# A decoder layer on one core: both halves of the state-space layer in one pass of each stage

## The edit

The inputs stage is called once and has 16 bodies (m), body m doing group m % 8 of half m // 8. The second half's x is loaded, normalised and turned into a second pair x_hi, x_lo between bodies 0 and 5, and its step sizes and sums are computed in bodies 6 to 9. TensorE turns these tiles into banks that the products C.B also use, with a wait for the copies out of them in each body from 2 on. The second half's x parts are stored to memory. The state-space stage is called once and has 16 rounds (g); round 8 is the first of the second half. For it the parts are loaded over those of the first half, chunk by chunk, at steps (7, 7) and (8, 4); acc is stored and loaded anew at steps (8, 5), (8, 6), (9, 1) and (9, 2). The products in on-chip memory are exchanged at rounds 4, 8 and 12 (before: at 4 in each half). All loops of these two stages are written out.

```diff
-def state_inputs(nc, sh, half):
+def state_inputs(nc, sh):
...
+    M = 2 * G
     CS_W = HALF + HALF // 2
+    TURN, STEPS, TURN_DT, SUMS, COLUMNS = range(2, 6), 6, 7, 8, 9
...
+        x_hi, x_lo = sb("x_hi", [P, KT, HALF], F32R), sb("x_lo", [P, KT, HALF], F32R)
...
+        prepare = [Prepare(sh, sb, 0, pin, rows, xn, sh.x_hi, sh.x_lo),
+                   Prepare(sh, sb, 1, prod[0:2], rows, xn, x_hi, x_lo)]
+        xs = [(sh.x_hi, sh.x_lo), (x_hi, x_lo)]
...
+                for m in range(3):
+                    load(m)
+                prepare[1].load(sp, prepare[0].xn_ok)
+                load(3)
+
+                sp.dma_start(sh.acc[:, :, :], sh.d_x.rearrange("(n p) e -> p n e", p=P)[:, 0:HT, :]).then_inc(
+                    acc_ld, 16)
+                store_sums(0)
+                store(0)
+                for m in range(4, M):
+                    load(m)
+                    if m == TURN[-1] + 3:
+                        sp.wait_ge(prepare[1].lo_ok, HT)
+                        for i, part in enumerate((x_hi, x_lo)):
+                            sp.dma_start(sh.d_xs[i], part[:, :, :].bitcast(F32)).then_inc(x_st, 16)
...
+                def beside(m, c):
+                    if (m, c) == (0, 1):
+                        turn_dt(0)
+                    if (m, c) == (0, 2):
+                        sums(0)
+                    if (m, c) == (1, 1):
+                        columns(0)
...
+                    if m >= 2 and c == 0:
+
+                        pe.wait_ge(out_ok, 4 * (m - 1))
+                    if m in TURN and c == 0:
+                        for t in range(2 * (m - TURN[0]), 2 * (m - TURN[0]) + 2):
+                            prepare[1].turn(pe, t)
+                    if m in TURN and c == 2:
+                        pe.wait_ge(prepare[1].lo_ok, 2 * (m - TURN[0]) + 2)
+                    if m == STEPS and c == 0:
+                        steps(1)
+                    if m == STEPS and c == 2:
+                        pe.wait_ge(z_ok, 2 * NQ)
+                    if m == TURN_DT and c == 1:
+                        turn_dt(1)
+                    if m == TURN_DT and c == 2:
+                        pe.wait_ge(dta_ok, 4)
+                    if m == SUMS and c == 0:
+                        sums(1)
+                    if m == SUMS and c == 2:
+                        pe.wait_ge(cs_ok, 6)
+                    if m == COLUMNS and c == 0:
+                        columns(1)
+                    if m == COLUMNS and c == 2:
+                        pe.wait_ge(col_ok, 4)
...
+                for m in range(M):
+                    r = m % 2
+                    for c in range(NC):
+                        i, q = c // NQ, c % NQ
+                        if q == 0:
+                            pe.wait_ge(w_lo_ok, 2 * m + i + 1)
+                        after(pe, conv_ok, 3 * (NC * (m - 1) + c + 1))
+                        in_proj(pe, pin[c], w_hi[:, r, i, :, :], w_lo[:, r, i, :, :], *xs[m // G], q).then_inc(in_ok, 1)
+                        beside(m, c)
+                        if c == 2 and m:
+                            products(m - 1)
+                products(M - 1)
...
+                        if c == 0 and m in TURN:
+                            for t in range(2 * (m - TURN[0]), 2 * (m - TURN[0]) + 2):
+                                prepare[1].high(act, t)
+                        if c == 1 and m == SUMS:
+                            copy_sums(1)
+                        if c == NC - 1 and m:
+                            for b in range(4):
+                                copy(m - 1, b)
+                        if c == NC - 1 and m == 0:
+                            copy_sums(0)
+                        if c == NC - 1 and m == STEPS:
+                            softplus(1)
...
+                        if m < 2 and c == NC - 1:
+                            prepare[1].statistics(dve, m)
+                        t = 2 * (m - TURN[0])
+                        if m in TURN and c == 0:
+                            for i in range(2):
+                                prepare[1].low(dve, t + i)
+                        if (m == TURN[0] - 1 and c == NC - 1) or (m in TURN[:-1] and c == 1):
+                            for i in range(2):
+                                prepare[1].normalise(dve, t + 2 + i)
+                        if m == STEPS and c == 0:
+                            add_bias(1)
+                        if m == TURN_DT and c == 0:
+                            steps(1)
+                        if m == TURN_DT and c == 1:
+                            decay(1)
+                        if m == COLUMNS and c == 1:
+                            columns(1)
+                gated(M - 1, NC - 1)
...
-def state_space(nc, sh, half):
+def state_space(nc, sh):
...
+    R = 2 * G
...
+            return HPG * (g % G) + s % HPG
...
+            return g // G * HT + s // HPG * NT
...
+                def load_parts(q):
+
+                    sp.wait_ge(gate_ok, NS * (G - 1) + HPG * (q + 1))
+                    t = slice(q * CHUNK, (q + 1) * CHUNK)
+                    for i, part in enumerate((sh.x_hi, sh.x_lo)):
+                        sp.dma_start(part[:, :, t].bitcast(F32), sh.d_xs[i, :, :, t]).then_inc(x_part_ld[q], 16)
+
+                def store_rows(q):
+                    sp.wait_ge(acc_ok, NT * (NQ * (G - 1) + q + 1))
+                    sp.dma_start(sh.d_x1[q * CHUNK:(q + 1) * CHUNK, :].rearrange("(t p) e -> p t e", p=P),
+                                 sh.acc[:, q * NT:(q + 1) * NT, :]).then_inc(x1_st[q], 16)
+
+                def load_rows(q):
+                    sp.wait_ge(x1_st[q], 16)
+                    at = HALF + q * CHUNK
+                    sp.dma_start(sh.acc[:, q * NT:(q + 1) * NT, :],
+                                 sh.d_x[at:at + CHUNK, :].rearrange("(t p) e -> p t e", p=P)).then_inc(acc_ld[q], 16)
+
+                BETWEEN = {(G - 1, 7): (load_parts, 0), (G, 4): (load_parts, 1), (G, 5): (store_rows, 0),
+                           (G, 6): (load_rows, 0), (G + 1, 1): (store_rows, 1), (G + 1, 2): (load_rows, 1)}
...
+                    if (g, s) in BETWEEN:
+                        act_on, q = BETWEEN[g, s]
+                        act_on(q)
...
-                walk(sp, step, NS, G, 0, swap=SWAP)
+                straight(step, NS, R, 0)
...
+                        if g == G and s % HPG == 0:
+                            pe.wait_ge(x_part_ld[q], 32)
...
+                    if i == 0 and u // NQ == G:
+                        dve.wait_ge(acc_ld[q], 16)
...
-            for half in range(2):
-                phase(state_inputs, half)
-                phase(state_space, half)
...
+            phase(state_inputs)
+            phase(state_space)
             phase(cross_attention)
```

More of the change, by code:

```diff
@@ L120, in load @@
             t = self.half * HT + 2 * i
+            if free:
+                sp.wait_ge(free, 2 * i + 2)
             sp.dma_start(self.x[:, 2 * i:2 * i + 2, :], xv[:, t:t + 2, :]).then_inc(self.x_ld[i], 16)
[L123 to L157, removed]
@@ new lines, in statistics @@
+    def statistics(self, dve, i):
+        half_tiles = range(i * HT // 2, (i + 1) * HT // 2)
+        for t in half_tiles:
+            dve.wait_ge(self.x_ld[t // 2], 16)
+            dve.bn_stats(self.stats[:, t, :], self.x[:, t, :]).then_inc(self.stat_ok, 1)
+        for t in half_tiles:
+            dve.wait_ge(self.stat_ok, t + 1)
+            dve.bn_aggr(self.mv[:, t, :], self.stats[:, t, :]).then_inc(self.mv_ok, 1)
+        dve.wait_ge(self.mv_ok, half_tiles[-1] + 1)
+        t = slice(half_tiles[0], half_tiles[-1] + 1)
+        dve.tensor_scalar(self.vare[:, t], self.mv[:, t, 1], LN_EPS, None, ALU.add).then_inc(self.vare_ok, 1)
@@ L177, in in_proj, with turn @@
-def in_proj(pe, bank, w_hi, w_lo, sh, q):
+                          self.x_hi[:, :, t * P:(t + 1) * P].bitcast(F32), ALU.subtract).then_inc(self.lo_ok, 1)
+    def turn(self, pe, t):
+        pe.wait_ge(self.xn_ok, t + 1)
+        after(pe, self.lo_ok, t - self.ring + 1)
+        for k in range(KT):
+            mm = pe.transpose(self.turned[t % self.ring][:, k * P:(k + 1) * P],
+                              self.xn[:, t % 2, k * P:(k + 1) * P], self.sh.ident[:, :])
+        mm.then_inc(self.turn_ok, 1)
@@ L290, in _ @@
                 sp.dma_start(alog[:, :], sh.d_alog.partition_broadcast(P)).then_inc(par_ld, 16)
[L291 to L311, removed]
+                for m in range(3):
[12 more added lines that the diff above has]
+                            sp.dma_start(sh.d_xs[i], part[:, :, :].bitcast(F32)).then_inc(x_st, 16)
+                    if m == SUMS + 3:
+                        store_sums(1)
+                    store(m - 3)
+                for m in range(M - 3, M):
+                    store(m)
                 for r in range(2):
-                    sp.wait_ge(cbt_st[r], 16 * G // 2)
-                sp.wait_ge(cs_st, 16)
+                    sp.wait_ge(cbt_st[r], 16 * M // 2)
```

(168 more changed lines are left out.)

368 lines of the change are left out of this document (135 added, 233 removed).

## The computation

```python
# x: (8, 256, 512) f32, worked on as 2048 tokens of 512; H, P, N, G, K = 32, 128, 128, 8, 4
proj = layernorm(x) @ in_proj_w.T
gate, hbc, dt = split(proj, [4096, 4096 + 6144])
hbc = silu(causal_depthwise_conv(hbc, conv_w, 4 taps) + conv_b)
hs, B, C = split(hbc, [4096, 4096 + 1024])      # 32 heads of 128; B, C in 8 groups of 128
dt = softplus(dt + dt_bias)
A_bt = -exp(A_log) * dt
# per sequence of 256 and head, in chunks of 64:
Y = einsum over (C_l . B_s) * exp(segsum(A_bt)) * (hs_s * dt_s)  +  carried states  +  D * hs
h = groupnorm(Y * silu(gate))                   # 8 groups of 512
x = x + (norm_w * h) @ out_proj_w.T
x = x + cross_attention(layernorm(x), ctx, ctx)
x = x + experts_ffn(layernorm(x))
```

## Where the time went without the edit

| before | us |
|---|---|
| median of 3 runs (lowest, highest) | 2224.56 (2220.9, 2225.03) |
| profiled execution, its own time | 2223.91 |
| its span | 2221.8 |
| TensorE busy | 2040.2 (92%) |
| VectorE busy | 1477.7 (67%) |
| ScalarE busy | 1262.1 (57%) |
| GpSimd busy | 883.0 (40%) |
| a waiting TensorE, 190 to 835, in all (state space, first half) | 12.2 |
| the last TensorE wait of the first inputs stage, for VectorE (at 149.7) | 6.58 |
| TensorE from 867 to 893 (inputs, second half: turns and step sizes): busy | 19.92 |
| VectorE from 53 to 151 (bodies of the first half): busy | 84.92 of 98.00 |
| DMA from 42 to 53 (load of acc, 2 MB, among others): GB/s | 219 |

### One profiled run, no edit

How to read it: one execution, slowest core, us unless ns; L and a number is a source line. 1 busy time by engine, 2 the same in 40 slices (tenths; PEclk the granted TensorE clock), 3 DMA queues, 4 the chain that set the end, 5 groups by cost and what they waited for, 6 DMA issues and landing times. The chain is left out here.

```text
span 2221.8 us, 32144 instructions
## 1 busy us (share of the span) xinstructions
PE 2040.2 (92%) x9864; PEld 1550.3 (70%) x9864; DVE 1477.7 (67%) x2206; ACT 1262.1 (57%) x2501; POOL 883.0 (40%) x694
## 2 busy tenths in 40 slices
PE   6977999999999996995999999999997799996898
PEld 4866788888888884784888888788886333331677
DVE  5875776776776764783867767767764777761653
ACT  3545665665665661553756656656653477774432
POOL 1333543543543532232535435435434123321542
PEclk9998999999999997997999999999999699998899
DMA  3224221222221203224212213312212778762523
GB/s 119 73 78 145 76 72 42 75 85 78 80 74 42 76 29 106 74 89 157 81 53 62 76 51 97 95 54 61 75 49 80 194 205 230 215 178 71 164 88 102
DMA packets 196075, 213.94 MB, mean 96 GB/s; under 512 B 18576, under 2 KB 125200, under 8 KB 195984
## 3 DMA queue, kind: packets, MB, share of 16 engines
q1 hardware_dynamic: 195552, 212.05, 31.9%
q10 hardware_dynamic: 432, 0.79, 0.2%
HBM read 172.42 MB, written 40.37 MB: 96 GB/s over the span
## 5 line engine op out<-in xcount | busy, mean ns | idle before, releaser
L1004 DVE SCALAR_TENSOR_TENSOR s_cb<-s_b_hs,convp,s_cb 128x510 f32<-128x510 f32 (+2 forms) x384 | 286.7, 747 | 358.1 <-ACT s_cb L883 340.3
L954 POOL TENSOR_TENSOR s_h_lo<-s_hf,s_h_hi 128x512 fp32r<-128x512 f32 x128 | 170.5, 1332 | 401.3 <-ACT s_h_hi L892 400.5
L883 ACT ACTIVATE s_cb<-s_b_hs,convp 128x512 f32<-128x512 f32 x128 | 99.4, 776 | 301.2 <-PE s_b_hs L182 300.5
L939 POOL TENSOR_TENSOR s_w_lo<-s_raw,s_w_hi 128x512 fp32r<-128x512 f32 x128 | 194.3, 1539 | 171.2 <-ACT s_w_hi L850 170.9
L1540 DVE TENSOR_REDUCE x_mx<-x_b_s 128x1 f32<-128x512 f32 x256 | 168.4, 686 | 87.1 <-PE x_b_s L1371 86.6
L869 ACT ACTIVATE s_lm<-s_csl,cs 128x128 f32<-128x128 f32 x512 | 200.0, 391 | 0.0
L1475 ACT ACTIVATE x_pt<-x_b_t 128x512 f32<-128x512 f32 x256 | 148.6, 597 | 76.0 <-PE x_b_t L1384 72.1
L182 PE MATMUL s_b_hs<-x_hi,s_w_hi 128*128 128x512 f32 x512 | 141.9, 400 | 34.3 <-POOL s_w_lo L939 28.8
L525 DVE SCALAR_TENSOR_TENSOR b_cb<-b_pin,convp,b_cb 128x510 f32<-128x510 f32 (+2 forms) x192 | 142.8, 745 | 38.1 <-ACT b_cb L465 28.4
L785 PE MATMUL s_b_out<-s_o_hi,s_h_hi 128*128 128x512 f32 x496 | 146.8, 418 | 13.8 <-DVE acc L992 13.8
L826 PE MATMUL s_b_y<-s_lm,s_xt 128*128 128x256 f32 x512 | 152.3, 379 | 0.0
(11 more groups left out here) (200 smaller groups left out, 4759.0 us busy)
## 6 DMA issues: line engine op xcount, KB each, us to landing
s_raw<-in_winT SPq DMA_DIRECT2D x128, 256.0 KB, 4.1
s_csl<-decay_rows SPq DMA_DIRECT2D x128, 256.0 KB, 3.6
s_raw<-in_woutT SPq DMA_DIRECT2D x64, 256.0 KB, 4.0
cbt_rows<-b_cbt SPq DMA_DIRECT2D x16, 768.0 KB, 3.5
s_cbt<-cbt_rows SPq DMA_DIRECT2D x32, 384.0 KB, 6.1
b_raw<-in_winT SPq DMA_DIRECT2D x32, 256.0 KB, 4.1
x_stack_q<-query_hi SPq DMA_DIRECT2D x32, 256.0 KB, 5.9
m_raw<-in_gu SPq DMA_DIRECT2D x32, 256.0 KB, 3.0
```

The costliest lines, as they stand in the source:

```text
L939: pool.tensor_tensor(w, src, hi.bitcast(F32), ALU.subtract).then_inc(lo_ok, 1)
L954: pool.tensor_tensor(h_lo[:, s2 // HPG, s2 % HPG, :], hf[:, s2 % 2, :], h_hi[:, s2 // HPG, s2 % HPG, :].bitcast(F32), ALU.subtract).then_i ...
L1004: dve.scalar_tensor_tensor(out=o, in0=two(b_hs[s % 2][:, :])[:, :, 0:S - d], scalar=sh.convp[:, bass.ds(j, 1), CTAPS - 1 - d], in1=o, op0= ...
```

## Forecast, written ahead of the run

TensorE was taken to bound both joined stages. Removing 197.1 us, less 109.0 and 19.5 of added work, left 68.6; less 16 and 18 of new waits, a gain of 34 us, to 2190 us, range 2166 to 2209.

## On the chip

The edit saved 0.88% of the run time.

The changed kernel takes 2205.45 us, the median of 4 runs (2199.71 to 2207.68), beside 2224.8 us for the kernel before on the same chips (4 runs, 2220.9 to 2225.46). The ratio is 0.9912 with a 95% interval of 0.99 to 0.9923: 19 us faster. The profiled execution of the changed kernel was the slowest of its four (2207.68 us, span 2206.0 against 2221.8 before), so the two traces differ by 15.8 us.

A forecast was written before the change was run, and what follows sets the result against it.

The forecast's parts named there:

- stretch between the halves goes: From the first half's last out projection (857.86) to the second half's first state-space matmul (1031.48): 173.6 us removed.
- start and end of the second state-space stage go: Second state-space stage: 680.3 us less eight steady rounds of 82.1 (656.8) leaves 23.5 us of filling and draining removed.
- eight more steady bodies: Inputs stage: eight added steady bodies of 13.63 us each cost 109.0 us.
- TensorE's work for the second half's x, dt, sums: Between bodies of the inputs stage: turns, step sizes and sums cost an estimated 19.5 us, from the 867 to 893 stretch.
- wait for the copies of the products: Inputs stage, after chunk 0: TensorE waits some 0.6 us in each of 14 bodies, 8 us in all.
- waits for VectorE, slow clock behind them, later start: Inputs stage: VectorE, 87% busy, gets statistics, two operations per step-size wait and low parts, costing another 8 us.
- round 8: TensorE waits 6 and 9 us for x parts issued late; with slow-clock matmuls after them, 18 us in all.
- TensorE as the bound: Both joined stages: TensorE waits only 12 us from 190 to 835, and steady bodies run at its pace.
- The exchange of acc: Round 8, in the strongest contrary case: loads with acc's exchange hold TensorE 40 us; with stretched bodies, about 2235 us.

## Afterwards

### Why the prediction was right in direction and too large in size

The prediction was 2190 us, a gain of 34, in a range of 2166 to 2209. Measured were 2205.45 us and a gain of 19. The range held the time; the gain was a little over half of what was forecast.

The main cause of the gain is that TensorE, busy 92% of the span and waiting only 12 us in 645 of a steady stretch, no longer stands through a second end of the state-space stage, a second start and end of the inputs stage, and a second start of the state-space stage. The stretch from the first half's last out projection to the second half's first state-space matmul took 173.6 us; in its place the one inputs stage is 154.5 us longer (the state-space stage starts at 328.80 and not at 174.31). What the change pays for it, beyond the work moved, is new waits of TensorE: two for the second half's x in round 8 (the first round of the second half), and those inside the bodies of the inputs stage. The first were forecast, 18 us for 20.4. The main cause why the gain fell short of the forecast is the second kind: TensorE asks VectorE for results too soon after handing over the data, and stood or ran slowly for some 25 us where 8 were forecast. Next comes the end of the second state-space stage, which was worth 13.6 us and not 23.5. With nothing changed but the place where the x loads are issued, two and three steps earlier, the kernel took 2186.21 us (ratio to the kernel before 0.9828, 0.9811 to 0.9844); with the hand-overs between TensorE and VectorE longer as well it took 2171.89 (0.9752, 0.9728 to 0.9776).

Term by term, from the two traces (us; gain positive). The trace of the changed kernel is of its slowest execution, so the sum is 15 us where the medians differ by 19:

| term | forecast | measured |
|---|---|---|
| stretch between the halves goes | 173.6 | 173.6 |
| start and end of the second state-space stage go | 23.5 | 13.6 |
| eight more steady bodies | -109.0 | -109.0 |
| TensorE's work for the second half's x, dt, sums | -19.5 | -13.2 |
| wait for the copies of the products | -8 | -5.3 |
| waits for VectorE, slow clock behind them, later start | -8 | -27.0 |
| round 8 | -18 | -20.4 |
| rounds written out | 0 | +6 |
| waits and slow clock at the start and end of the state-space stage | 0 | about -3 |
| sum, to the end of that stage | 34.6 | 15.3 |

- TensorE as the bound: right. Its busy time is the same before and after (2040.2 and 2038.4 us), and taking 16.1 us of its waits away in round 8 shortened the span by 20.6.
- The start and end of the second state-space stage, forecast as 23.5 us from 8 rounds of 82.1: mis-sized. I doubled one half of a round, 41.05 us. The other half takes 42.15, so eight rounds of the kernel before, with 1.4 more after its exchange of products, are 666.7 us of the stage's 680.3, and 13.6 are left. A whole period has to be read from one mark to the same mark again.
- The second half's turns, step sizes and sums, moved between bodies, 19.5 us: too high by 6, as it was read from a stretch that ran partly at the slow clock (0.74 granted).
- TensorE's waits for ScalarE's copies of the products out of the banks that the turns also use: right in kind, 0.38 us a body and not 0.6.
- New waits for VectorE, forecast as 8 us because it is 87% busy and gets more work: this is the step that failed. The share of 87% said that there was room, and there was: with more time for the hand-overs VectorE still stood idle for 2.27 us just ahead of a late result. But the price is set by how soon TensorE asks for a result: one chunk (a quarter of a body, 2.7 us of TensorE) after handing over, for statistics and a normalise that take VectorE 3.8 us behind the chunk's own 3.8, or for a ScalarE chain of three functions and two table loads. TensorE waited 3.8, 5.5, 7.2 and 1.8 us there, ran at 1.2 GHz behind the longer ones, and lost 22.0 between the bodies and 2.8 ahead of the first products (the wait of 3.8 was 1.0 in the kernel before). The rest of the 27.0, about 2, is not theirs: the first body began 3.4 us later (35.27 and not 31.85), behind step-size matmuls at half pace, while six kernels with the same program up to there began it at 32.0 to 34.0, and some matmuls behind it ran faster than before. Shifting one of these by a body gained nothing (2207.08 and 2203.2 us), since TensorE then met the next one; with nearly all of them lengthened, and the x loads left late, the kernel took 2188.74 us and the inputs stage ended 11.8 us earlier. That TensorE's waits are from short hand-overs is shown for these 11.8 us; for the rest it is read from the rows only, above all for dt, which that kernel still placed too late (a wait of 4.4 us, in a body that is 9 us too long), and for B and C behind ScalarE's functions for dt (2.2 us).
- Round 8, where TensorE waits for x parts that are loaded over those in use: right, wait by wait. 6 and 9 us were forecast, 7.0 and 9.1 measured, with 2.5 and 2.2 of slow clock behind them. Moving the issue took all of it away (the two half rounds fell from 50.99 and 52.26 to 41.98 and 40.89 us), so it was the time of the issue and not the traffic.
- The exchange of acc (x plus the result) through memory cost nothing visible: the half rounds after round 8 are 42.19, 40.9 and 41.99, as in any round.
- Not forecast: rounds without a loop are 0.27 us shorter (82.89 for 83.16), and the 1.4 us that followed each exchange of the products is gone: 2.8 us for the first half by its rows, and as much for the second. Only the traces show this; a kernel with the loops kept was not tried.

### What to carry to other kernels

When work is moved out of a stage boundary into the steady loop of the bounding engine, its price is less its length than the hand-overs it brings. For each, count the bounding engine's time from handing the data over to asking for it back, and compare it with the other engine's queue ahead of the result; a low busy share does not help an in-order queue. If removing one such wait moves the end by nothing, as in two runs here, look at the next hand-over behind it before calling the first one harmless.

A load that must overwrite a buffer in use should be issued as soon as the last reader is done: here both loads, issued three steps ahead of their use (some 30 us) and not one or none, were worth 20 us.

### What was not expected of the hardware

A wait of TensorE can cost more than its length: behind waits of 7.0 and 9.1 us the next 12 matmuls took 5.2 and 4.9 us and not 2.7. Also a wait of 3.8 us was enough, the products after it starting 1.4 us apart and not 0.66, while behind 1.1 us the matmuls ran at full pace.

What such a wait costs is not fixed. Near the end of the state-space stage TensorE waits about 2.06 us in every kernel here, and the code is the same; first the changed kernel, then the one with longer hand-overs and late x loads:

```profile
1682.79 2.05 PE L874 MATMUL s_b_out<-s_o_hi,s_h_hi 128*128 128x512 f32 x4
...
1688.05 1.16 PE L874 MATMUL s_b_gate<-s_o_hi,s_h_hi 128*128 128x512 f32 x4
```

```profile
1665.91 1.17 PE L876 MATMUL s_b_out<-s_o_hi,s_h_hi 128*128 128x512 f32 x4
...
1668.75 1.07 PE L876 MATMUL s_b_gate<-s_o_hi,s_h_hi 128*128 128x512 f32 x4
```

The 12 matmuls take 5.3 us in the one (granted clock 0.50 from 1683 to 1687) and 2.8 in the other (1.00). From that wait's end to the last matmul group of the stage it is 11.0, 12.6 or 14.2 us in the eight traces, so up to 3 us between two of them are no effect of a change.

The same start of the kernel ran at different paces: in the changed kernel the first 12 step-size matmuls took about 5.1 us (27.17 to 32.27) although the granted clock from 27 to 33 is 1.00 in the records, and in the kernel with the x parts early the stage's first body began 2.8 us sooner (32.48 and not 35.27) with the same program up to there; its first products came 1.1 us sooner. A difference of 3 us between two traces near a stage's start is therefore not evidence.
